# Another order of the weight update between two sweeps, and four loads requested earlier

## The edit

In the tail, VectorE no longer computes `dz_sums[:, LO]` ahead of its first chain; GpSimd does, right behind `dz_both`. The low half of the new layer-1 weights moves on VectorE from behind the first chain to behind the third; so that `wk_t` still holds those weights then, the new biases get a buffer of their own, `bias_new`. ScalarE copies `p_g0` ahead of casting `dz_sums`, and TensorE multiplies it by `raw_k` ahead of summing the bias gradient. The buffer `x_t2` (8,000 bytes per partition) and its semaphores live through both sweeps; SyncE requests its first four tiles behind the last stores of `xt_dram` in the gradient sweep, and no longer in the first four steps of the block sweep.

```diff
         adam_parts = (
             (flat(raw_v[:, :, :]), flat(raw_w[:, 1]), flat(raw_q[:, :, :]), flat(wk_t[:, :, :])),
             (flat(g0_raw[:, :, :]), flat(raw_w[:, 0]), flat(raw_q[:, :, :]), flat(raw_k[:, :, :])),
-            (raw_v[0:33], raw_b[:, :, :], raw_q[0:33], wk_t[0:33]))
+            (raw_v[0:33], raw_b[:, :, :], raw_q[0:33], bias_new[:, :, :]))
...
 # SyncE, end of the gradient sweep
+                for r in range(2):
+                    sp.wait_ge(x_stored[r], 16 * PAIRS * B // 2)
+                for b in range(4):
+                    sp.dma_start(x_t2[:, b].rearrange("p h k t -> p (h k t)").bitcast(F32),
+                                 xt_dram[b, 0:1].rearrange("a p n -> p (a n)")).then_inc(x2_loaded[b], 16)
                 for c in range(CHUNKS):
                     sp.wait_ge(h_stored[c], 16 * B)
-                for r in range(2):
-                    sp.wait_ge(x_stored[r], 16 * PAIRS * B // 2)
...
 # GpSimd, tail
                 po.tensor_tensor(dz_both[:, :, :], dz_sum[:, :, 0, :], dz_sum[:, :, 1, :], ALU.add).then_inc(both_ready, 1)
+                po.wait_ge(sumh_ready, 1)
+                po.tensor_tensor(dz_sums[:, LO], dz_both[:, :, :], dz_sums[:, HI],
+                                 ALU.subtract).then_inc(suml_ready, 1)
...
 # ScalarE, tail
                 scaled(0, p_g1[:, :])
+                act.wait_ge(g0_added, PAIRS * B)
+                nc.scalar.copy(flat(g0_raw[:, :, :]), p_g0[:, :]).then_inc(g0_copied, 1)
                 act.wait_ge(both_ready, 1)
                 nc.scalar.copy(dz_sums[:, HI], dz_both[:, :, :]).then_inc(sumh_ready, 1)
-                act.wait_ge(g0_added, PAIRS * B)
-                nc.scalar.copy(flat(g0_raw[:, :, :]), p_g0[:, :]).then_inc(g0_copied, 1)
...
 # VectorE, tail
-                dve.wait_ge(sumh_ready, 1)
-                nc.vector.tensor_tensor(dz_sums[:, LO], dz_both[:, :, :], dz_sums[:, HI],
-                                        ALU.subtract).then_inc(suml_ready, 1)
-
...
-                    if n == 0:
-                        dve.wait_ge(newh_ready, 1)
-                        nc.vector.tensor_tensor(flat(new_w1[:, LO]), new, flat(new_w1[:, HI]), ALU.subtract)
+                dve.wait_ge(newh_ready, 1)
+                nc.vector.tensor_tensor(flat(new_w1[:, LO]), adam_parts[0][3], flat(new_w1[:, HI]), ALU.subtract)
...
 # TensorE, tail
+                pe.wait_ge(g0_copied, 1)
+                whole_product(p_k, raw_k, g0_raw).then_inc(adam_t, 1)
                 pe.wait_ge(suml_ready, 1)
                 for h in (HI, LO):
                     last = mm(p_dx[:, :], ones[:, :], dz_sums[:, h].rearrange("p l d -> p (l d)"),
                               start=(h == HI), stop=(h == LO))
                 last.then_inc(gb_filled, 1)
 
-                pe.wait_ge(g0_copied, 1)
-                whole_product(p_k, raw_k, g0_raw).then_inc(adam_t, 1)
...
 # SyncE, block sweep
-                    if retrieves(s) and s.i < B:
+                    if retrieves(s) and s.i < B and not (alone(s) and s.i < 4):
                         load_turned(s, s.i)
```

More of the change, by code:

```diff
@@ L130, in audio_tower @@
         ln_eps = sb_keep("ln_eps", [128, 1])
+        x_t2 = sb_keep("x_t2", [128, 4, 2, KT, TOK], F32R)
+        x2_loaded = [keep.enter_context(nc.semaphore(f"x2_loaded{i}")) for i in range(4)]
         bn_scale = sb_keep("bn_scale", [128, 2, KT * E])
@@ L136, in audio_tower @@
                        (g1, v1, b1, m1, be1), (g2, v2, b2, m2, be2), h_dram, xt_dram,
-                       eye, bias_on, new_w1, new_qz, new_bias, minus_half, ln_eps, bn_scale, bn_shift)
+                       eye, bias_on, new_w1, new_qz, new_bias, minus_half, ln_eps, bn_scale, bn_shift, x_t2, x2_loaded)
         with ExitStack() as ex:
@@ L142, in audio_tower @@
             block_sweep(nc, wr, br, (w1, w2, wo), bo, h_dram, xt_dram, out, ffn_w, bn_scale, bn_shift,
-                        eye, bias_on, new_w1, new_qz, new_bias, minus_half, ln_eps)
+                        eye, bias_on, new_w1, new_qz, new_bias, minus_half, ln_eps, x_t2, x2_loaded)
 def gradient_sweep(nc, x, blur, wk, wq, wv, wlr, blr, ws, bs, norm1, norm2, h_dram, xt_dram,
-                   eye, bias_on, new_w1, new_qz, new_bias, minus_half, ln_eps, bn_scale, bn_shift):
+                   eye, bias_on, new_w1, new_qz, new_bias, minus_half, ln_eps, bn_scale, bn_shift, x_t2, x2_loaded):
     x_rows = x.rearrange("b (p r) d -> b p (r d)", r=2 * NJ)
@@ L220, in gradient_sweep @@
         bn_eps = sb("bn_eps", [128, 2, KT * E])
+        bias_new = sb("bias_new", [33, 2, D])
         p_z0 = psum("p_z0", [128, 512])
@@ L899, in block_sweep @@
 def block_sweep(nc, wr, br, ffn_raw, bo, h_dram, xt_dram, out, ffn_w, bn_scale, bn_shift,
-                eye, bias_on, new_w1, new_qz, new_bias, minus_half, ln_eps):
+                eye, bias_on, new_w1, new_qz, new_bias, minus_half, ln_eps, x_t, x_loaded):
     h_j = h_dram.rearrange("b (p j) d -> b j p d", j=NJ)
@@ L929, in block_sweep @@
         yb = sb("yb", [TOK, D])
-        x_t = sb("x_t2", [128, 4, 2, KT, TOK], F32R)
         rsl = sb("rsl", [TOK, 2, D])
@@ L966, in block_sweep @@
         const_v = sem("const_v")
-        x_loaded = [sem(f"x2_loaded{i}") for i in range(4)]
         h_loaded = [sem(f"h_loaded{b}") for b in range(B)]
```

## The computation

```python
h = tok(x)                                  # max-pool and blur: 8 x 1500 tokens of 256
h = h + attn(layernorm(h))
h = h + ffn(layernorm(h))                   # 8 experts, three 256x256 layers each, gated per token

def attn(x):                                # test-time training of a 2-layer net
    keys, queries, values = x @ Wk, x @ Wq, x @ Wv
    alr = (sigmoid(x @ Wlr + blr) * 0.1).reshape(-1)
    def loss(Ws, bs):
        return sum(mean((lmm(Ws, bs, keys) - values) ** 2, -1).reshape(-1) * alr)
    gWs, gbs = grad(loss)(Ws, bs)           # one gradient over all tokens
    step = lambda p, g: p * (1 - LR * WD) - LR * g / (sqrt(g * g) + EPS)
    return lmm(step(Ws, gWs), step(bs, gbs), queries)

def lmm(Ws, bs, x):
    for i in range(2):
        x = x + silu(x @ Ws[i] + bs[i])
    return x
```

## Baseline

| | before |
|---|---|
| median of three executions | 2615.47 us |
| profiled execution, its own time | 2612.58 us |
| its span in the trace | 2610.7 us |
| busy: PE, DVE, ACT, POOL | 96%, 62%, 64%, 28% |
| granted TensorE clock, slices 11 and 12 of 40 | 0.7 and 0.7 (0.9 elsewhere) |
| PE busy, slices 11 and 12 | 5 and 6 tenths (9 elsewhere, but 2 in the first) |

### Profiler output for the unedited kernel

The page is one execution under the profiler, slowest core; times in us unless marked ns, Lnnn a source line. Parts: engine busy times, 40 slices in busy tenths (PEclk is TensorE's granted clock), DMA queues, the critical chain, the costliest instruction groups (busy, mean ns, idle before and its releaser), DMA issues.

```text
span 2610.7 us, 45594 instructions
## 1 busy us (share of the span) xinstructions
PE 2503.4 (96%) x15365; PEld 2237.6 (86%) x15365; DVE 1618.7 (62%) x3320; ACT 1664.9 (64%) x2982; POOL 742.5 (28%) x843
## 2 busy tenths in 40 slices
PE   2999999999569999999999999999999999999998
PEld 2999999999458888888888888888888888888887
DVE  3777777776666656565665656656565665656554
ACT  2666666666346666666666666666676666666665
POOL 5888888885340011010101100011011001101100
PEclk9999999999779999999999999999999999999999
DMA  3232322221330121110112111021211012111000
GB/s 124 102 110 111 114 97 95 98 101 61 89 114 23 32 64 32 55 42 17 49 32 65 33 49 35 15 64 33 60 37 43 23 33 64 32 55 34 24 9 9
DMA packets 82029, 148.85 MB, mean 57 GB/s; under 512 B 5327, under 2 KB 74802, under 8 KB 79794
## 3 DMA queue, kind: packets, MB, share of 16 engines
q1 hardware_dynamic: 81794, 145.97, 17.1%
HBM read 72.22 MB, written 49.15 MB: 46 GB/s over the span
## 4 chain that ended last, share of the span: by engine, by line
PE 70%; POOL 1%; issue 1%; DVE 0%; DMA 0%; SPq 0%; ACT 0%; ACTq 0%; DVEq 0%; POOLq 0%
PE p L1436 61%; PE p_z L1436 7%; PE p_t L1442 2%; POOL ffn_w L1183 0%; DMA acc<-in_L_ffn_W_dram 0%; PE p_z L1506 0%; POOL rstd L1166 0%; POOL feat L1177 0%; SPq L1132 0%; POOL var_eps L1161 0%; SPq L1093 0%; DVE ffn_w L1419 0%; PE p_z L1502 0%; DVE rs L1395 0%; ACT h1f L1198 0%
## 5 line engine op out<-in xcount | busy, mean ns | idle before, releaser
L1436 PEld LDWEIGHTS p<-ffn_w,h2s 128*125 128x125 f32 x4608 | 583.6, 186 | 30.8 <-issue 5.2
L1436 PE MATMUL p<-ffn_w,h2s 128*125 128x256 f32 x4608 | 597.7, 282 | 2.3 <-DVE h2s L1313 2.2
L1436 PE MATMUL p<-h1s,ffn_w 128*128 128x500 f32 x2304 | 565.4, 394 | 1.6 <-DVE h1s L1313 1.6
L1436 PE MATMUL p<-xt_use,ffn_w 128*128 128x500 f32 x2304 | 560.6, 392 | 0.0
L1313 DVE TENSOR_TENSOR h2s<-h2f,h2s 128x500 fp32r<-128x500 f32 x384 | 261.5, 681 | 415.2 <-ACT h2s L1203 413.7
L1436 PEld LDWEIGHTS p<-xt_use,ffn_w 128*128 128x128 f32 x2304 | 426.1, 188 | 80.5
L1436 PEld LDWEIGHTS p<-h1s,ffn_w 128*128 128x128 f32 x2304 | 420.0, 189 | 78.4 <-DVE h1s L1313 2.0
L1198 ACT ACTIVATE h2f<-p,bn_shift,bn_scale 128x500 f32<-128x500 f32 x384 | 295.0, 768 | 296.1 <-PE p L1436 296.0
L1313 DVE TENSOR_TENSOR h1s<-h1f,h1s 128x500 fp32r<-128x500 f32 x384 | 260.8, 679 | 222.1 <-ACT h1s L1203 214.6
L1306 DVE SCALAR_TENSOR_TENSOR acc<-p,gate,acc 125x256 f32<-125x256 f32 x768 | 329.8, 474 | 85.7 <-PE p L1436 59.6
L1198 ACT ACTIVATE h1f<-p,bn_shift,bn_scale 128x500 f32<-128x500 f32 x384 | 299.3, 779 | 15.6 <-PE p L1436 15.6
(11 more groups left out here) (220 smaller groups left out, 3635.5 us busy)
## 6 DMA issues: line engine op xcount, KB each, us to landing
xt_dram<-x_t SPq DMA_DIRECT2D x48, 500.0 KB, 3.3
x_t<-xt_dram SPq DMA_DIRECT2D x96, 250.0 KB, 7.9
xt_use<-xt_new SPq DMA_DIRECT2D x24, 1000.0 KB, 10.0
h_dram<-hbuf SPq DMA_DIRECT2D x24, 500.0 KB
res<-h_dram SPq DMA_DIRECT2D x96, 125.0 KB
out_dram<-acc SPq DMA_DIRECT2D x24, 500.0 KB
rows<-in_x_dram SPq DMA_DIRECT2D x8, 1250.0 KB
rows<-in_x_dram SPq DMA_DIRECT2D x8, 1000.0 KB
```

Source lines behind the costliest of these rows:

```text
L1436: last = mm(dst, left(h, k), right(g, k), start=start and n == 1, stop=stop and n == 3 * KT, skip_group_check=True)
```

## Forecast, written ahead of the run

The prediction took VectorE's chain to bound the stretch between the sweeps and TensorE the rest; 4.4 us from the tail plus 1.8 us from the early tiles made 6.2 us, from 2615.5 to 2609.3 us, range 2605.5 to 2613.0 us.

## Timing with the edit

About level: a run takes 0.3% less time than it did.

| kernel | median us | the kernel before, beside it | ratio, 95% interval |
|---|---|---|---|
| the whole change | 2606.66 (7 executions) | 2614.95 (7) | 0.997 [0.996, 0.998] |

The kernel became 8.3 us faster. Against the 29 executions of the kernel before that stood beside the experiments (median 2613.05 us) it is 6.4 us. The profiled execution took 2606.66 us, with a span of 2604.6 us, 6.1 us under the span before.

What follows compares the result with a forecast made beforehand.

Steps and rivals of the forecast that it cites:

- The tail's order: Between the sweeps: VectorE starts its first chain 3.1 us earlier and drops 1.4 us behind it; 4.3 to 4.5 us.
- The early tiles: Start of block sweep: the first retrieval's 3.19 us tile wait goes, weight casts limit the gain; 0.4 to 3.2, taken 1.8 us.
- the rest of the span: Outside the stretch between the sweeps: TensorE busy nine tenths or more of each slice, little room to hide or absorb anything.
- The rival, that weights and GpSimd pace the first macro step: First macro step: early-load gain vanishes, part of the tail's returns in weight waits; about 2612 us; within 0.2%, chance 0.35.

## Review

### Why the forecast held the time but not its sum

**The main cause of the gain is threefold: the tail between the sweeps is 3.3 us shorter, four turned tiles are there when the second sweep starts, worth about 2 us up to the experts, and the other addresses of the buffers shorten the steady loop by 2.7 us.** These sizes are read from the eight traces taken in all, kernels with each part against kernels without it, and they sum to 8.0 us. The measured gain was 8.3 us against the kernel before timed with it (2606.66 against 2614.95 us) and 6.4 us against a larger set of executions of the kernel before (2613.05 us). The forecast was 2609.3 us, a gain of 6.2 us, from two terms. The time fell inside its range, in part by luck: one term was 1.1 us too large and one of 2.7 us was missing.

**The tail's order: right mechanism, too large a size.** The forecast said that VectorE, the path between the sweeps, would start its first chain 3.1 us earlier, lose an idle wait of 0.68 us and hide an operation of 0.69 us at the end, 4.4 us together. All three happened. But the tail, from the start of the last `dz1` to the start of its last operation, went from 31.97 to 28.73 us, only 3.2 us. Its first part, up to the last operation on layer 0's gradient, is not touched by the change and took from 5.95 to 6.82 us in the eight traces, with TensorE's `p_dx` products ahead of it at 1.68 us in the shortest and 2.55 us in the longest. From that operation on, all five kernels with the old order took 25.21 to 25.23 us and both with the new one 21.91 and 21.92 us: the order is worth 3.3 us. The step that failed is that the chain would keep its durations when started earlier. It now runs while GpSimd still adds up the bias gradient: its first two operations took 0.96 and 1.38 us where they had taken 0.68 and 0.43 us, 1.2 us more. With GpSimd's addition held back until those two were done, they took 0.69 and 0.43 us and the tail 27.69 us; the first of them also began behind the addition ahead of the one held back. The Trainium skill's page "SBUF — State Buffer", section "SBUF: two separate sides", has VectorE and GpSimd lock one shared pair of ports for a whole instruction where VectorE works in a two-port mode, or with two inputs in SBUF against a GpSimd operation that reads SBUF. The trace agrees: the second operation, 1.38 us long from 671.89, ended 0.29 us behind the addition, which ran from 671.45 to 672.98 us.

With the new order alone, the turned tiles loaded as before, the kernel took 2610.32 us against 2613.05 us. The ratio has an interval of 0.9979 to 0.9997, below 1. Between executions with the same mean granted clock, the medians differ by 3.4 us at 0.980 to 0.982 and by 3.4 us at 0.986 to 0.988.

**The early tiles: about the size forecast.** The forecast took 1.8 us of the first retrieval's wait of 3.19 us, because ScalarE has to cast the first expert weights ahead of its first retrieval activation. The wait went: behind the tail's last start the first retrieval came after 1.55 us, before after 4.94 us. The activation did stand behind the weights' casts, as said: it came 6.4 us behind the tail's last start instead of 8.1 us, so that 1.7 us were left. From the tail's last start to the first transpose of the gates, where the experts begin, three kernels with early tiles took 63.26, 62.20 and 62.20 us, and five without took 64.00, 63.07, 64.48, 65.82 and 66.11 us. The means differ by 2.1 us, but the sets overlap, since the level of TensorE's clock differs between them. Where the second retrieval took about 2.9 us and the third about 1.6 us, two kernels with early tiles took 62.20 us each and two without 64.00 and 64.48 us, 2.0 us more on average. In the two traces compared directly, before and after the whole change, the difference is only 0.7 us (64.00 to 63.26). After the change the second retrieval ran faster, 1.82 instead of 2.89 us, but then the clock fell back: the third ran at 1.2 instead of 2.4 GHz, 2.90 us instead of 1.61 us, and the second layer behind it took 1.48 instead of 0.87 us. Of the three kernels with early tiles only this one shows that. The reader who compares one pair of traces reads the spread of the clock as part of the change.

**What was missing: the loop.** The forecast took the rest of the span, where it read TensorE as busy nine tenths and more in every slice (the first shows two tenths, the last eight), as untouched. Ten macro steps of the loop took 1548.2 us before and 1545.7 us after. To let the tiles be loaded early, their buffer was moved ahead of the other buffers, and so buffers of the second sweep got other addresses. Moving that buffer alone, with its semaphores numbered as before, gave 1545.4 us; renumbering the semaphores alone gave 1548.4 us; the new order of the tail alone gave 1548.2 us. All five kernels with the new place have a loop of 1545.3 to 1545.7 us, all three with the old place one of 1548.2 to 1548.4 us. In the times, moving buffer and semaphores together with nothing loaded earlier gave 2612.26 us against 2613.05 us, a ratio of 0.9995 with an interval of 0.9986 to 1.0004, which can't tell 2.7 us from nothing. At a mean granted clock of 0.980 to 0.981 its nine executions (2610.27 to 2612.99 us) all lie below the fifteen of the kernel before (2613.00 to 2617.05 us), while its two at 0.987 lie among the fourteen there; the size rests on the traces. Why the addresses matter is open: between the starts of neighbouring matmuls no place of the step changed by more than about 0.02 us on average, some up and more down.

**The rival, that weights and GpSimd pace the first macro step, so that part of the gain is given back:** the pacing is there, one tile each 5 us on GpSimd, but it passes an earlier start on. Its operations stood 4.5 us earlier from the first tile's statistics to the experts.

### What to carry to other kernels

When a chain of one engine is moved earlier, look at what the other engines do in the stretch that it moves into: here GpSimd's additions took back 1.2 us of 4.4 us. A buffer that is moved for one purpose changes the addresses of those allocated behind it, so test the move by itself, and compare the length of a stretch that the change doesn't touch. With a tuned kernel, gains of some microseconds are better read from stretches in several traces, and from executions at equal granted clock, than from one pair of spans.

### What the runs showed of the hardware

The addresses of buffers in SBUF changed the pace of a loop in which TensorE is busy all the time: 154.8 us per macro step with one placement, 154.5 us with the other, the same in eight traces, and moving one buffer alone was enough. And in a stage of waits the level of TensorE's clock differed from trace to trace: the last 24 matmuls, behind a wait of 2.23 us in every kernel, took 3.11 us in the trace before and 4.37 us after, and the stretch from the tail to the gates ranged from 63.07 to 66.11 us among kernels that are the same there but for addresses, semaphores and the tail ahead of it. Each kernel was traced once, so what sets the level is open.
